# The bias of a small linear layer: a product of one row, or of 128 rows with 127 of them zero

## The chip, the core and the metric

The kernel runs on one core of one Trainium2 chip. The metric is the device time of one execution in microseconds (us). Five engines work side by side: TensorE (PE, matrix products, with its weight loads shown apart as PEld), VectorE (DVE), ScalarE (ACT), GpSimd (POOL) and SyncE (SP, which here issues DMAs). Each runs its own instructions in order and waits on semaphores for the others.

## The reference, cut to what matters

Four layers run one after the other; each adds attention(x) times silu(feed-forward(x)) to x. The change lies in the feed-forward part of layer 0, which is three blocks of two linear layers each:

```
h = x
for blk in range(3):
    y = qlora_linear(h, ..., biases[2*blk], ...)       # 128 -> 128, with a bias
    y = layernorm(y, ln_gamma[blk], ln_beta[blk])
    y = gelu(y)
    y = qlora_linear(y, ..., biases[2*blk+1], ...)
    h = y + h
```

There are 8 sequences of 512 tokens, each token a vector of 128 numbers. The bias of the first linear layer of a block is one row of 128 numbers that is added to every token.

## The kernel before, in words

Layer 0 works on chunks of two sequences (`CHUNKS` is 4, `B` is 2). Attention is cut into 64 units of 64 queries, 16 units in a chunk, and the loop over slots (`l0_slots`) interleaves them by hand: in a slot TensorE does the values of unit s-2 (`scratch,pt`, 16 matmuls of 128 rows), the scores of unit s (`mask_rest,identb`, then `kT,qx`, 16 matmuls of 32 rows), transposes of unit s-1 (`ident,p`, 8) and one of `ident,o`. A single-precision product stands in the trace as two MATMUL records, each with a weight load of its own.

The blocks of the feed-forward part are put into fixed slots between these (6 to 15 after a chunk's first unit). `block_in` makes the first linear layer of a block for one sequence: it writes the bias into a PSUM bank with a product, `mm(y, ones[0:1], fb_row[:, blk])`, whose contraction is one row long, and adds four products of 128 rows (`wf,nT` or `wf,hT`) to it. With 4 chunks, 2 sequences and 3 blocks there are 24 bias products. Then DVE takes the moments, POOL the reciprocal root, DVE normalizes, TensorE transposes (`ident,normed`), ACT does gelu, and `block_out` makes the second linear layer with one product of 128 rows and 512 columns (`scratch,wf`).

All of it is prepared in `layer0_prepare`: POOL fills constants in a chain (each fill waits for the one before), ACT and SP issue the loads, DVE makes the weights `wf0`, and `meet()` holds all five engines until every one of them has come there. SP then issues the remaining loads (`load_ahead`), for which DVE waits before the first unit of attention.

Of the kernel before, what the change touches and what calls it, by code (L numbers as in the profile page):

```python
# [14 lines left out]
P = 128  # L15
D = 128
# [29 lines left out]
class Kernel:  # L46
# [557 lines left out]
    def layer0_prepare(self):  # L604
        k, io = self, self.io
# [13 lines left out]
        k.A.dma_start(k.sc0[:, :, :], io["L0_scT"].rearrange("i d o -> d i o")).then_inc(*k.l0_products.up(16))  # L619
        k.A.dma_start(k.la0[:, :, :], io["L0_la"].rearrange("i r d -> r i d")).then_inc(*k.l0_products.up(16))  # L620
        k.A.dma_start(k.lb0[:, :, :], io["L0_lbT"].rearrange("i r o -> r i o")).then_inc(*k.l0_products.up(16))
        k.fb_row, k.fb_col = k.sb("fb_row", [1, 3, D]), k.sb("fb_col", [D, 6])
        k.ln_g0, k.ln_b0 = k.sb("ln_g0", [D, 3]), k.sb("ln_b0", [D, 3])
        k.load(k.fb_row[:, :, :], io["L0_fb"].rearrange("(j two) o -> two j o", two=2)[0:1], k.A)
        k.load(k.fb_col[:, :], io["L0_fbT"], k.A)
        k.load(k.ln_g0[:, :], io["L0_lngT"], k.A)
        k.load(k.ln_b0[:, :], io["L0_lnbT"], k.A)
# [93 lines left out]
    def l0_pe(self):  # L721
        k, T, W = self, self.T, 64
# [84 lines left out]
        def block_in(c, b, blk):  # L807
            h = k.hT[:, b * S:(b + 1) * S] if blk else k.nT0[c % 2][:, b, W:W + S]
            if blk:
                T.wait_ge(k.b0_h.sem, 6 * c + 2 * (blk - 1) + b + 1)  # L810
            else:
                T.wait_ge(k.l0_in.sem, 2 * c + b + 1)
            if blk == 0:
                if c <= 2:
                    k.after(T, k.l0_v, 4 * (c + 1) + 1 + b)
                if c == 3:
                    k.after(T, k.l0_x, 2 * (c - 1) + b + 1)
            y = k.bank(6 + b)
            k.mm(y, k.ones[0:1, :], k.fb_row[:, blk, :].unsqueeze(1).broadcast_to([1, 4, D]), stop=False)
            for t in range(TPB):  # L820
                m = k.mm(y[:, t * P:(t + 1) * P], h[:, t * P:(t + 1) * P], k.wf0[:, 2 * blk, :], start=False)
            m.then_inc(*k.b0_y.up())
# [37 lines left out]
        for s, due in k.l0_slots():  # L860
# [11 lines left out]
            for c in due(12):  # L872
                block_in(c, 0, 2)
# [26 lines left out]
            for c in due(9):  # L900
                block_in(c, 0, 1)
# [14 lines left out]
            for c in due(6):  # L916
                block_in(c, 0, 0)
                block_in(c, 1, 0)
# [2686 lines left out]
```

## Time and profile before

| | us |
|---|---|
| median of 3 runs | 3195.06 |
| lowest and highest run | 3188.94 and 3198.41 |
| span of the profiled execution, first to last instruction | 3186.6 |
| busy in that span: PE, DVE, ACT, POOL | 3070.1, 2384.5, 1831.2, 856.5 |

For the profiled execution its span is given, not a device time of its own; the runs' times also hold what lies around the span. The page of the profile shows shares over four layers with different limits, so a change in layer 0 is read from layer 0's stretch, which lies at about 14 to 529 us.

### The profile page before, as it was taken

The numbers are of one execution on the slowest core, as the hardware profiler recorded it, in microseconds if no ns is written. First come the engines' busy times: TensorE is split into PE (matmuls) and PEld (weight loads), VectorE is DVE, ScalarE is ACT, GpSimd is POOL, SyncE is SP. The second block draws the span as 40 slices with busy tenths as digits, with TensorE's granted clock in tenths as the row PEclk, the third lists the DMA queues.
The fourth block names the chain that finished last, engine by engine and source line by source line (L and its number), as shares of the span: only waits on it lengthen the run. The fifth ranks groups of instructions, "written<-read, shape, count | busy, mean of one in ns | idle before, by whom it ended". The sixth has DMA issues, their size and how long they took to land. (4 is left out here: it accounts for less than half of the span.)

```text
span 3186.6 us, 57933 instructions
## 1 busy us (share of the span) xinstructions
PE 3070.1 (96%) x20342; PEld 2412.7 (76%) x20342; DVE 2384.5 (75%) x5016; ACT 1831.2 (57%) x4246; POOL 856.5 (27%) x707
## 2 busy tenths in 40 slices
PE   6999998999999999997899999999999999999998
PEld 5777675666666678785778888888888888888887
DVE  5878776565566555556868888888888888888888
ACT  3455543654655444433756666666666666666666
POOL 2111101100100100002423344443434444343443
PEclk9999998999999999998999999999999999999999
DMA  2000101000000000003001100011100110000100
GB/s 56 2 5 36 45 27 50 1 1 1 1 1 1 1 1 1 1 1 81 1 1 23 23 9 16 21 23 23 23 9 16 21 23 23 10 23 14 23 1 27
DMA packets 43554, 53.08 MB, mean 17 GB/s; under 512 B 8645, under 2 KB 27272, under 8 KB 43272
## 3 DMA queue, kind: packets, MB, share of 16 engines
q1 hardware_dynamic: 39298, 47.02, 5.9%
q8 instruction: 168, 2.75, 0.4%
q10 hardware_dynamic: 3974, 2.37, 0.3%
q14 instruction: 114, 0.93, 0.1%
HBM read 38.63 MB, written 10.75 MB: 15 GB/s over the span
## 5 line engine op out<-in xcount | busy, mean ns | idle before, releaser
L75 PE MATMUL banks<-scratch 128*128 128x128 f32 (+3 forms) x3648 | 715.7, 325 | 11.5 <-ACT scratch L2999 8.9
L75 PEld LDWEIGHTS banks<-scratch 128*128 128x128 f32 x3648 | 482.9, 192 | 77.0 <-issue 60.3
L75 PE MATMUL banks<-lower 128*128 128x128 f32 (+2 forms) x2688 | 506.7, 354 | 1.2 <-DMA lower<-in_L_w2T 0.6
L75 PEld LDWEIGHTS banks<-lower 128*128 128x128 f32 (+1 forms) x2688 | 343.1, 193 | 165.9 <-issue 164.7
L75 PEld LDWEIGHTS banks<-scratch,tb 128*128 128x128 f32 x2560 | 356.6, 191 | 102.1 <-issue 61.7
L75 PE MATMUL banks<-scratch,tb 128*128 128x128 f32 x2560 | 368.5, 275 | 0.0
L3442 POOL TENSOR_TENSOR scratch<-scratch,aT 128x1024 f32<-128x1024 f32 x128 | 358.8, 2803 | 4.5 <-DVE aT L3264 4.5
L83 DVE SCALAR_TENSOR_TENSOR scratch<-scratch,tb 128x512 f32<-128x512 f32 (+3 forms) x512 | 340.1, 706 | 8.4
L3434 POOL TENSOR_TENSOR scratch<-backwards,nn 128x512 f32<-128x512 f32 x128 | 133.3, 1042 | 736.2 <-ACT nn L3354 736.2
L83 DVE SCALAR_TENSOR_TENSOR scratch<-tb,nn,banks 128x512 f32<-128x512 f32 (+3 forms) x512 | 267.8, 544 | 75.8 <-PE banks L75 71.7
L3264 DVE TENSOR_TENSOR aT<-banks,turn 64x1024 f32<-64x1024 f32 x256 | 312.9, 1222 | 5.7
L3377 ACT ACTIVATE scratch<-banks 128x384 f32<-128x384 f32 (+1 forms) x384 | 200.0, 521 | 182.9 <-PE banks L79 182.9
L75 PE MATMUL banks<-nT,w 128*128 128x512 f32 x544 | 282.1, 602 | 3.0 <-DVE aT L3264 1.6
L3368 ACT ACTIVATE scratch<-scratch,mn 128x512 f32<-128x512 f32 (+3 forms) x512 | 282.8, 566 | 0.4 <-DVE mn L3298 0.2
L3254 DVE TENSOR_TENSOR scratch<-banks,turn 128x512 f32<-128x512 f32 x256 | 176.5, 690 | 138.3 <-PE banks L75 137.1
L3298 DVE CUSTOM_DVE_ANT_0 scratch<-scratch,tb,coef 128x512 f32<-128x512 f32 (+3 forms) x512 | 261.8, 549 | 0.0
L75 PEld LDWEIGHTS banks<-minus_half,sT 128*128 128x128 f32 x2048 | 239.2, 192 | 2.0 <-ACT sT L3347 2.0
L75 PE MATMUL banks<-minus_half,sT 128*128 128x1 f32 x2048 | 236.4, 245 | 1.2 <-ACT sT L3343 1.2
L79 PEld LDWEIGHTS banks<-ident,scratch 128*128 128x128 f32 x1408 | 171.0, 141 | 72.2 <-issue 69.6
L1474 DVE TENSOR_TENSOR lower<-lower,banks 128x512 f32<-128x512 f32 x160 | 109.0, 686 | 155.7 <-ACT lower L1687 155.5
L79 PE MATMUL banks<-ident,scratch 128*128 128x128 f32 x1408 | 219.2, 273 | 2.1 <-ACT scratch L3368 1.4
L3360 ACT ACTIVATE scratch<-scratch 128x384 f32<-128x384 f32 (+1 forms) x384 | 215.4, 562 | 8.0 <-DVE scratch L83 6.4
(422 smaller groups left out, 4957.1 us busy)
## 6 DMA issues: line engine op xcount, KB each, us to landing
tb<-head_rows SPq DMA_DIRECT2D x32, 512.0 KB, 7.0
turn<-head_turns SPq DMA_DIRECT2D x64, 128.0 KB, 2.7
head_turns<-loads SPq DMA_DIRECT2D x16, 256.0 KB, 2.8
head_turns<-rotation SPq DMA_DIRECT2D x16, 256.0 KB, 3.2
xs<-in_x SPq DMA_DIRECT2D x8, 256.0 KB
w<-in_L_Wqk SPq DMA_DIRECT2D x16, 128.0 KB, 2.0
out<-xs SPq DMA_DIRECT2D x8, 256.0 KB, 2.3
lower<-in_L_w3T ACTq DMA_DIRECT2D x1, 1280.0 KB, 9.2
```

The costliest lines, as they stand in the source:

```text
L75: return self.T.matmul(out, lhsT, rhs, start=start, stop=stop, skip_group_check=True)
L79: return self.T.matmul(out, in_, self.ident[0:n, 0:n], start=start, stop=True, is_transpose=True, skip_group_check=True)
L83: return self.V.scalar_tensor_tensor(out, a, s, b, op0, op1)
L1474: V.tensor_tensor(k.hidden[:, e % 2, m, b * S:(b + 1) * S], k.gated_h[:, m, :], k.bank(2 * m + 1), ALU.mult).then_inc(*k.l1_hid[m].up())
L3254: V.tensor_tensor(t["qk"][:, i * S:(i + 1) * S], k.bank(2 + i), hd["turn"][:, 0, :], ALU.mult).then_inc(*(k.h_ck if i else k.h_cq).up())
L3264: x = V.tensor_tensor(k.sines[there, :].rearrange("p (i s) -> p i s", i=2), k.bank(2, 2)[here, :, :], hd["turn"][here, 1, :].unsqueeze(1). ...
L3298: x = V.tensor_tensor_reduce(y, y, view(hd["tb"][:, 2, i * P + 127:i * P + 128], [[-1, n]]), k.coef[:, h:h + 1], 3e38, ALU.add, ALU.min, t ...
L3360: A.activation(y, y, ACT.Ln, bias=1.0).then_inc(*k.h_ln.up())
L3368: x = A.activation(y, y, ACT.Exp, bias=t["mn"][:, i:i + 1], scale=-1.0, accum_out=t["sum"][:, i:i + 1])
L3377: A.activation(t["pt"][:, lo:hi], k.bank(7 if piece == 1 else 6)[:, 0:hi - lo], ACT.Identity).then_inc(*k.h_pt.up())
L3434: G.tensor_tensor(t["dk"][:, :, :], k.backwards[:, :].unsqueeze(1).broadcast_to([P, 4, P]), t["nn"][:, 4:8].unsqueeze(2).broadcast_to([P, ...
L3442: G.tensor_tensor(t["qk"], t["qk"], k.sines, ALU.add).then_inc(*k.h_rot.up())
```

## The change

The bias is written by a product over 128 rows. The weights are `first_row`, a matrix with ones in its first row and zeros below, and `fb_row` has the bias in its first row and zeros below, so that the sum is the same. POOL gets three fills more, and ACT waits for them before it issues the load of `fb_row`.

```
-        k.fb_row, k.fb_col = k.sb("fb_row", [1, 3, D]), k.sb("fb_col", [D, 6])
+        k.fb_row, k.fb_col = k.sb("fb_row", [P, 3, D]), k.sb("fb_col", [D, 6])
         k.ln_g0, k.ln_b0 = k.sb("ln_g0", [D, 3]), k.sb("ln_b0", [D, 3])
-        k.load(k.fb_row[:, :, :], io["L0_fb"].rearrange("(j two) o -> two j o", two=2)[0:1], k.A)
+        k.first_row = k.sb("first_row", [P, P])
+        k.fill(k.first_row[:, :], 0.0)
+        k.fill(k.first_row[0:1, :], 1.0)
+        k.fill(k.fb_row[:, :, :], 0.0)
+        k.A.wait_ge(k.pool.sem, k.pool.n)
+        k.load(k.fb_row[0:1, :, :], io["L0_fb"].rearrange("(j two) o -> two j o", two=2)[0:1], k.A)
...
-            k.mm(y, k.ones[0:1, :], k.fb_row[:, blk, :].unsqueeze(1).broadcast_to([1, 4, D]), stop=False)
+            k.mm(y, k.first_row[:, :], k.fb_row[:, blk, :].unsqueeze(1).broadcast_to([P, 4, D]), stop=False)
```

On TensorE, in the slot in which the first blocks of a chunk's two sequences begin, the rows stand as follows (`ident,p_1` are transposes of the attention, `scratch,pt_1` the values):

```order
 L79 MATMUL banks<-ident,p_1 128x128 [waits l0_oc,l0_exp]
 L79 MATMUL banks<-ident,p_1 128x128 x3
-L75 MATMUL banks<-fb_row,ones 128x512 [waits l0_v,l0_in]
+L75 MATMUL banks<-fb_row,first_row 128x512 [waits l0_v,l0_in]
 L75 MATMUL banks<-wf,nT_0 128x128 x4
-L75 MATMUL banks<-fb_row,ones 128x512 [waits l0_v,l0_in]
+L75 MATMUL banks<-fb_row,first_row 128x512 [waits l0_v,l0_in]
 L75 MATMUL banks<-wf,nT_0 128x128 x4
 L75 MATMUL banks<-scratch,pt_1 128x128 [waits l0_v,l0_pt]
```

Nothing has moved: the same product stands at the same place with the same waits, with other weights.

On POOL, in the chain of fills before `meet()` (`minus_half` is the last constant, `sel` the first mask of layer 0):

```order
 L97 AFFINE_SELECT identb<-identb 128x128 [waits pool_done]
 L93 MEMSET minus_half 128x16 [waits pool_done]
+L93 MEMSET first_row 128x128 [waits pool_done]
+L93 MEMSET first_row 1x128 [waits pool_done]
+L93 MEMSET fb_row 128x384 [waits pool_done]
 L93 MEMSET sel 128x256 [waits pool_done]
 L97 AFFINE_SELECT sel<-sel 32x256 [waits pool_done] x8
```

Everything that POOL does from `sel` to `meet()` now stands behind three more fills.

On ACT's queue, among the loads at the start:

```order
 L620 DMA loads<-in_L_la 32x6x128
 L621 DMA loads<-in_L_lbT 32x6x128
-L72 DMA fb_row<-in_L_fb 1x3x128
+L72 DMA fb_row<-in_L_fb 1x3x128 [waits pool_done]
 L72 DMA fb_col<-in_L_fbT 128x6
 L72 DMA ln_g<-in_L_lngT 128x3
```

The load of `fb_row` and the 19 issues behind it on ACT now wait for POOL.

## Rows read from the trace of the kernel before

**Rows 1.** The page's head.
```profile
span 3186.6 us, 57933 instructions
```

**Rows 2.** Windows: us, busy of PE, PEld, DVE, ACT, POOL, clock, DMA share, GB/s.
```profile
40.00:520.00 480.00, 456.93 (x3309) 340.54 (x3309) 367.12 (x947) 247.69 (x364) 47.99 (x89) 0.96 0.05 19
```

**Rows 3.** PE's waits, 40 to 520 us: total us, times, longest; first, last of five.
```profile
PE banks L75 <- ACT pt L1126: 5.7, 12, 0.7
...
PE banks L79 <- ACT p L1121: 2.4, 4, 0.8
```

**Rows 4.** The bias products by tile: duration in ns, least, median, greatest.
```profile
L75 PE MATMUL banks<-fb_row,ones x48: 587/692/1035, 79.2 to 491.3; 1*128 1x512 f32 x48
```

**Rows 5.** Timeline of PE, two bias products: start, us, what.
```profile
79.21 1.12 PE L75 MATMUL banks<-fb_row,ones 1*128 1x512 f32 x2
80.26 1.16 PE L75 MATMUL banks<-wf,nT 128*128 128x128 f32 x8
81.35 1.12 PE L75 MATMUL banks<-fb_row,ones 1*128 1x512 f32 x2
82.40 1.82 PE L75 MATMUL banks<-wf,nT 128*128 128x128 f32 x8
84.02 2.96 PE L75 MATMUL banks<-scratch,pt 128*128 128x128 f32 x16
86.81 0.59 PE L75 MATMUL banks<-mask_rest,identb 128*128 128x512 bf16 x2
```

**Rows 6.** Timeline of the weight loads (PEld) behind a bias product.
```profile
80.26 0.97 PEld L75 LDWEIGHTS banks<-wf,nT 128*128 128x128 f32 x8 [0.76 <-issue]
```

**Rows 7.** Timeline of PE, the last bias product's followers.
```profile
491.83 1.16 PE L75 MATMUL banks<-wf,hT 128*128 128x128 f32 x8
492.82 1.95 PE L75 MATMUL banks<-scratch,pt 128*128 128x128 f32 x16
494.61 0.38 PE L75 MATMUL banks<-mask_rest,identb 128*128 128x512 bf16 x1
```

**Rows 8.** Timeline, two products of 128 rows and 512 columns: PE, then a load.
```profile
504.91 1.88 PE L75 MATMUL banks<-scratch,wf 128*128 128x512 f32 x4
506.62 1.95 PE L75 MATMUL banks<-scratch,pt 128*128 128x128 f32 x16
...
505.34 0.19 PEld L75 LDWEIGHTS banks<-scratch,wf 128*128 128x128 f32 x1 [0.24 <-issue]
```

**Rows 9.** Timeline of the start: POOL's fills, the last work before `meet()`, and after.
```profile
2.55 0.11 POOL L93 MEMSET minus_half<- 128x16 f32 x1
2.72 0.31 POOL L93 MEMSET sel<- 128x256 f32 x1
...
12.89 0.52 POOL L93 MEMSET o<- 128x128 f32 x2
...
13.36 0.41 DVE L702 TENSOR_TENSOR wf<-wf,banks 128x256 f32<-128x256 f32 x1
14.08 0.87 DVE L973 BATCH_NORM_STATS2 bn<-xs 128x6 f32<-128x128 f32 x4 [0.30 <-PEq L69]
...
32.78 0.20 DVE L89 TENSOR_SCALAR rest<-rp 128x3 f32<-128x3 f32 x1 [1.74 <-DMA gate_w<-in_L_gr]
```

**Rows 10.** A PE wait behind a bias product (at 240.97 us): timeline of PE.
```profile
248.87 0.63 PE L79 MATMUL banks<-ident,p 128*128 128x128 f32 x4 [1.31 <-ACT scratch L1133]
```

**Rows 11.** Windows around bias products, columns as in the second group.
```profile
79.20:82.60 3.40, 3.40 (x14) 1.75 (x14) 2.52 (x10) 1.93 (x4) 0.00 (x0) 1.00 0.00 0
82.80:86.10 3.30, 3.30 (x17) 3.30 (x17) 1.36 (x10) 0.00 (x0) 2.29 (x6) 0.50 0.00 0
322.00:325.50 3.50, 3.50 (x16) 1.70 (x14) 3.13 (x10) 1.88 (x3) 0.00 (x0) 1.00 0.22 83
222.70:226.00 3.30, 3.30 (x14) 2.87 (x14) 2.38 (x10) 0.23 (x1) 0.00 (x0) 0.50 0.12 35
250.00:256.70 6.70, 6.70 (x28) 5.37 (x26) 2.50 (x11) 2.47 (x3) 1.95 (x4) 0.50 0.00 0
```

## The prediction

> **What bounds the kernel now.** I read the page first, then layer 0 alone, since the change touches nothing else. The page gives a span of 3186.6 us [rows 1]; the median of the runs shown is 3195.06 us, so 8.5 us lie between that span and the median. The terms below are differences worked out in the profiled execution, and I put them on the median.
>
> Layer 0's loop was read next as one window from 40 to 520 us: TensorE is busy for 456.93 of 480 us, DVE for 367.12, ACT for 247.69 [rows 2]. The reader is to see that TensorE is the limit and that nobody else is near. The list of its waits confirms it: five kinds, from 5.7 us for `pt` of ACT down to 2.4 us for `p` of ACT, 19.1 us in all [rows 3]. TensorE works through its order with small stops, and a microsecond taken out of its stream should come off the loop, except where the next stop is set by work that was not itself released by TensorE.
>
> Busy does not mean streaming at full rate, so I looked at single stretches. The bias product is 24 products, 48 matmul records, of 587 to 1035 ns [rows 4].
>
> **The change part by part.**
>
> *The 24 products.* The timeline starts the first bias product at 79.21, its four followers `wf,nT` (8 records) at 80.26, and the second bias product at 81.35 [rows 5]. A bias product thus holds the stream for 80.26 - 79.21 = 1.05 us. Two products of the same 512 columns with 128 rows, `scratch,wf` at 504.91, are followed at 506.62 by the next group: 1.71 us for two, 0.855 us for one [rows 8]. That is 0.195 us more for the product with one row. The trace shows why: the weight loads of `wf` come only at 80.26, together with their own first matmul, after 0.76 us without a load in which nothing was waited for [rows 6]; between products of 128 rows the next load starts at 505.34, while the product is still running, after a pause of 0.24 us [rows 8].
>
> Two costs lie beside the product. Eight records of 128 rows followed by 128 rows take half of the 16 records that go from 492.82 to 494.61, that is 0.895 us; the eight behind a bias product take 491.83 to 492.82, 0.99 us, since the first has to wait for its weights: 0.095 us [rows 7]. And the eight at 80.26 which stand between two bias products take 1.09 us instead of 0.99, so coming to a bias product costs another 0.10 us [rows 5, 7]. Together 0.195 + 0.095 + 0.10 = 0.39 us for a product, 24 x 0.39 = 9.4 us.
>
> A product of 128 rows whose weights are `first_row` has not been run, so I bound it: as costly as now (gain nothing), or as cheap as `scratch,wf` (0.39). I take the second, as that has the same rows, columns, type and kind of wait ahead of it. One of the 24 I take off: behind the product at 240.97 TensorE waits 1.31 us for ACT's copy [rows 10], so that saving only lengthens this wait. Term: -9.0 us.
>
> *The clock.* In three places TensorE's granted clock falls from 2.4 to 1.2 GHz on or just behind bias products. From 79.20 to 82.60 us TensorE was busy for all of 3.40 us, with two bias products, and from 82.80 to 86.10 the clock is 0.50; the same level stands at 222.70 to 226.00 and at 250.00 to 256.70 [rows 11]. What such a stretch costs is read from the same work at both levels: 8 records of `wf` take 1.62 us (82.40 to 84.02) against 0.99, the 16 of `scratch,pt` 2.79 (84.02 to 86.81) against 1.79 [rows 5, 7]; so 1.63 us for the first stretch, about the same for the second of that length, 3.2 for the third, twice as long. Before the first fall no engine kept TensorE waiting; what sets that work apart is that the product uses one row of the array. If a product of 128 rows counts as more work, these falls go. Bounds: 0 and 6.4 us. Against the full sum: the same sequence at 322.00 to 325.50 kept 1.00 [rows 11], so the fall is not certain either way; and the third has TensorE's 1.31 us wait right ahead of it [rows 10], which stays. I take the first two and half of the third. Term: -4.8 us.
>
> *The start.* POOL gets three fills. By a fill of 16 elements in a row at 0.11 us and of 256 at 0.31, with 0.06 us from one to the next (2.66 to 2.72) [rows 9], 128 elements cost 0.20 and 384 some 0.42: 0.26 + 0.26 + 0.48 = 1.0 us; the fill of one partition lies between 0.17 and 0.26, as short as the one of 16 or as long as its row. All of POOL's chain is later by that. Its last fill ends at 12.89 + 0.52 = 13.41, DVE's last work at 13.36 + 0.41 = 13.77, and `meet()` lets DVE go on at 14.08 [rows 9]. DVE covers 0.36 us; the rest, 0.65 us, delays `meet()`. From there it is handed on whole: SP issues its loads after `meet()`, and DVE stands 1.74 us at 32.78 for the last of them [rows 9]. ACT's load of `fb_row`, with its 19 issues behind, waits for POOL only until about 3.7 us and is covered by the ten microseconds up to `meet()`. Term: +0.65 us.
>
> *Given back.* A faster TensorE arrives earlier at stops that ACT or DVE set. Most of these were themselves released by TensorE a slot before and move along; I give back about a tenth of 13.8, between nothing and the whole 19.1 us of the list turned against it: +1.4 us.
>
> Sum: -9.0 - 4.8 + 0.65 + 1.4 = -11.8 us; 3195.06 - 11.8 = 3183 us.
>
> **What the Trainium skill would say.** The page "TensorE: Matmul & The Clock Gate" of the Trainium skill, in Part 3 on packing small matmuls, says that weight loads overlap running matmuls only when their row groups differ. By that rule no load would run ahead between products of 128 rows either, and the change would bring 3195.06 + 0.65 = 3195.7 us; the rows on `scratch,wf` speak against it [rows 8], and it is the rival "no gain" below. The same page of the Trainium skill, Part 1 on the clock gate, ties the clock to how busy the engine has been; by busy time alone the clock at 79.20 to 82.60 should have stayed [rows 11], and the term for the clock would be nothing.
>
> **The rivals.**
>
> *The clock does not follow the rows.* The 127 zero rows may add nothing that keeps the clock, or new falls come elsewhere for those that go. The stretch at 322.00, with the same two products and no fall [rows 11], speaks for chance more than for rows. Then -9.0 + 0.65 + 0.9 (a tenth given back) = -7.4: 3187.6 us.
>
> *No gain: the load does not run ahead for these weights.* It would have to be tied to something else than the number of rows, say to the wait in front of the product. Against it: `block_out` waits for gelu in front of its product just so. Then only the start is left: 3195.7 us.
>
> *More of the clock.* The runs lie up to 9.5 us apart, and the median may hold more falls than the profiled execution. With all three stretches gone and one or two more of 1.6 us each, 9.4 + 6.4 + 2.4 - 0.65 = 17.5: 3177.5 us.
>
> *Slower: TensorE runs into ACT.* TensorE, done sooner, stands in front of ACT's copies (`pt` and `scratch` [rows 3, 10]), and in these pauses the clock falls. A fall costs 1.6 to 3.2 us. To eat the 9.0 - 0.65 us of the products and then 9.6 us it takes 18 us, eleven short stretches in four chunks, where three stand now at these places. For it speaks the fall at 250.00, ahead of which TensorE had waited for ACT; against it that the price has to be paid in nearly every block.
>
> **How the numbers follow.** About 0.3% or 9.6 us is what a measurement of this kernel can tell from no change. Chances: the forecast 0.56 (3179 to 3186, likeliest 3183); more of the clock 0.08; the clock unaffected 0.24 (3187.6, from 3185 to 3190); no gain 0.07; slower 0.05. The forecast's range lies mostly beyond 3185.5, which is 0.3% faster: 0.85 of 0.56, with all of 0.08 and a fifth of 0.24, makes 0.60 for faster. Slower 0.05; the same 0.35. The range from 3176 to 3190 leaves out no gain, slower, and part of "more of the clock", under 0.2.
>
> **What would show it.** Products: in the new trace `wf` should start 0.86 us after a bias product, not 1.05, with loads that start before their matmul, and the eight records behind should take 0.9 us. Clock: no stretch at 1.2 GHz right behind two bias products; TensorE's mean clock over layer 0's loop above 0.96. Start: DVE's first moments at about 14.7 instead of 14.08. Given back: a list of TensorE's waits longer than 19.1 us by a microsecond or two. I am wrong if `wf`'s first load still comes with its own matmul, if the falls stay at the same number, or if the waits for ACT grow by more than five microseconds.

## The result and the profile after

| | before | after |
|---|---|---|
| median, 16 runs each | 3189.39 us (3183.44 to 3199.12) | 3181.69 us (3175.40 to 3189.54) |
| ratio, 95% interval | | 0.9975 (0.9965 to 0.9985) |
| the same again, 9 and 5 runs | 3191.41 us (3186.00 to 3194.82) | 3177.32 us (3175.24 to 3182.20) |
| ratio, 95% interval | | 0.9958 (0.9945 to 0.9972) |

The changed kernel is faster, by 7.7 us in the first set and by 14.1 us in the second; 11.8 us was forecast. The first set's median lies within the 0.3% that were set as the bound of "the same", the second's beyond it. In the experiments below, one run of l0_before (548.25 us) and one of l0_rows64 (535.38 us), each over 1.5% above the fastest of its kernel, are left out.

The page of the kernel after begins with a span that is longer than that of before [rows 1], as the execution that was profiled is the slowest of its 16:

```profile
span 3188.0 us, 57936 instructions
```

So layer 0 is read by itself. The bias products by tile, with least, median and greatest duration in ns, which answer to [rows 4]:

```profile
L75 PE MATMUL banks<-fb_row,first_row x48: 592/595/1061, 80.3 to 477.4; 128*128 128x512 f32 x48
```

The timeline of TensorE at the first two of them, which answers to [rows 5], and under it one weight load:

```profile
80.31 1.02 PE L75 MATMUL banks<-fb_row,first_row 128*128 128x512 f32 x2
81.17 1.05 PE L75 MATMUL banks<-wf,nT 128*128 128x128 f32 x8
82.06 1.02 PE L75 MATMUL banks<-fb_row,first_row 128*128 128x512 f32 x2
82.92 1.05 PE L75 MATMUL banks<-wf,nT 128*128 128x128 f32 x8
83.81 1.95 PE L75 MATMUL banks<-scratch,pt 128*128 128x128 f32 x16
85.60 0.59 PE L75 MATMUL banks<-mask_rest,identb 128*128 128x512 bf16 x2
...
80.74 0.19 PEld L75 LDWEIGHTS banks<-wf,nT 128*128 128x128 f32 x1 [0.24 <-issue]
```

The product now holds the stream for 81.17 - 80.31 = 0.86 us instead of 1.05, and the eight records behind it for 82.06 - 81.17 = 0.89 instead of 1.09. The load of `wf` starts at 80.74, while the product runs until 81.17. The 16 records of `scratch,pt` take 1.79 us, where they took 2.79 at the lower clock.

The windows of layer 0's loop, of the two stretches at these products, and of one stretch that is slow (columns as in [rows 2]; they answer to [rows 2, 11]):

```profile
40.00:520.00 480.00, 450.42 (x3334) 340.79 (x3334) 374.67 (x978) 249.21 (x367) 49.14 (x94) 0.97 0.06 20
80.30:83.70 3.40, 3.40 (x21) 2.44 (x20) 2.63 (x10) 2.02 (x4) 0.18 (x1) 1.00 0.00 0
83.70:87.10 3.40, 3.36 (x31) 2.73 (x31) 2.65 (x16) 0.00 (x0) 2.72 (x6) 1.00 0.00 0
241.00:244.30 3.30, 3.01 (x8) 2.00 (x9) 0.38 (x1) 2.50 (x4) 0.71 (x1) 0.50 0.02 5
```

Behind the first two products the clock stays at 2.4 GHz. Of the three places of [rows 11] only the third is slow still, for 3.4 us instead of 6.8; by the clock record of the traces, 33.8 us lay at 1.2 GHz between 50 us and the end of layer 0 (at 529.57 us) before, and 19.9 us lie there after (end at 516.88).

The waits of TensorE from 40 to 520 us (us in total, times, longest), which answer to [rows 3]:

```profile
PE banks L79 <- ACT scratch L1138: 5.7, 4, 2.1
PE banks L75 <- ACT pt L1131: 5.7, 12, 0.7
PE banks L79 <- DVE o L972: 4.0, 7, 1.0
PE banks L79 <- DVE normed L89: 3.9, 7, 0.6
PE banks L79 <- ACT p L1126: 2.2, 3, 0.8
PE banks L79 <- DVE aT L83: 0.5, 1, 0.5
```

22.0 us where 19.1 stood. But the window ends at 520 us, where the kernel before has 1.6 us of these waits still ahead (the seventh for `o`, and that for `aT`): up to the end of layer 0 it is 20.7 us before and 22.0 after. The wait that [rows 10] shows, behind the product at 240.97, has grown from 1.31 to 1.70 us, and the fall of the clock at 241.0 comes in it:

```profile
241.29 1.09 PE L79 MATMUL banks<-ident,p 128*128 128x128 f32 x4 [1.70 <-ACT scratch L1138]
```

And the start, which answers to [rows 9]: a copy and the last fill of POOL, and the first work of DVE behind `meet()`:

```profile
10.14 0.93 POOL L133 COPY mask_rest_first<-mask_rest 128x128 bf16<-128x128 bf16 x1
...
14.44 0.52 POOL L93 MEMSET o<- 128x128 f32 x2
...
15.31 0.29 DVE L978 BATCH_NORM_STATS2 bn<-xs 128x6 f32<-128x128 f32 x1 [1.87 <-PEq L69]
```

DVE now stands 1.87 us before `meet()` lets it go at 15.31, 1.23 us later than at 14.08. Layer 0's last addition is the surest mark of where the layer ends; here it is of before, then of after:

```profile
528.88 0.69 DVE L1037 TENSOR_TENSOR xs<-xs,banks 128x512 f32<-128x512 f32 x1 [0.48 <-PE banks L79]
```

```profile
516.19 0.69 DVE L1042 TENSOR_TENSOR xs<-xs,banks 128x512 f32<-128x512 f32 x1 [0.49 <-PE banks L79]
```

Layer 0 ends 12.7 us earlier, although it begins 1.2 us later. The rest of the same execution is 14 us longer, with nothing changed in it. The experiments take these two apart.

### The profile page after: what moved, and what is told of

Read it like the earlier page. It is cut to its first block and busy times, and to the rows that moved or that the text cites. A ratio compares the mean times of both kernels' runs of the same rounds, so it can differ in the third digit from the quotient of the medians.

```text
span 3188.0 us, 57936 instructions
## 1 busy us (share of the span) xinstructions
PE 3067.9 (96%) x20342; PEld 2419.3 (76%) x20342; DVE 2383.6 (75%) x5016; ACT 1830.3 (57%) x4246; POOL 856.8 (27%) x710
## 5 line engine op out<-in xcount | busy, mean ns | idle before, releaser
L3439 POOL TENSOR_TENSOR scratch<-backwards,nn 128x512 f32<-128x512 f32 x128 | 133.3, 1042 | 736.1 <-ACT nn L3359 736.1
```

Of the source, the lines that this page charges most:

```text
L3439: G.tensor_tensor(t["dk"][:, :, :], k.backwards[:, :].unsqueeze(1).broadcast_to([P, 4, P]), t["nn"][:, 4:8].unsqueeze(2).broadcast_to([P, ...
```

## Experiments

**Layer 0 alone.** The kernels whose name begins with l0 leave out layers 1 to 3 and store x after layer 0:

```
                         k.layer0_prepare()
                         k.layer0()
                     k.scope = with_layer1
-                    ...
+            for b in range(SEQS):
+                k.Y.dma_start(k.io["out"][b]..., k.xs[:, b * TPB:(b + 1) * TPB, :])
```

l0_before. 

> Layer 0 of the kernel before alone; layers 1 to 3 are left out, and the output is x after layer 0. It is the base for the runs beside it, since layers 1 to 3 vary by several us from one execution to the next. Both theories: about 540 us, with layer 0's last addition ending near 529 us, and about six stretches at 1.2 GHz between 50 and 520 us.

Measured: 537.36 us (535.87 to 540.43).

l0_after. 

> Layer 0 of the changed kernel alone, layers 1 to 3 left out. Theory 1 (the 128 rows hide the weight loads and keep the clock): 9 to 13 us below layer 0 of the kernel before, that is 9.0 for the products, 2 to 6 for the clock, less 1.2 for the later start and some given back. Theory 2 (only the products gain, the clock does not follow the rows): 7 to 8 us below, with as many stretches at 1.2 GHz. Theory 3 (most of it is given back in waits for ACT and DVE): 2 to 5 us below, and the waits of TensorE longer by that.

Measured: 525.49 us (524.08 to 527.51), 11.9 us less, and no run of the one reaches the other. That is theory 1's span, and theories 2 and 3 are out as to the size.

**64 rows.** The same gaps with more rows, to part the gaps from the clock:

```
-            k.mm(y, k.first_row[:, :], k.fb_row[:, blk, :]....broadcast_to([P, 4, D]), stop=False)
+            k.mm(y, k.first_row[0:64, :], k.fb_row[0:64, blk, :]....broadcast_to([64, 4, D]), stop=False)
```

l0_rows64. 

> Layer 0 alone, with the changed kernel's bias product over 64 rows instead of 128 (63 of them zero). Theory 1 (what stops the loads is that the number of rows differs from the neighbours' 128, and the clock follows the number of rows): the gaps of the one-row product come back, 1.05 us from the product to its followers, +9 us on layer 0 of the changed kernel, with no more stretches at 1.2 GHz than that one has. Rival (only a product of a single row is slow): 0.86 us to its followers, and the time of layer 0 of the changed kernel. Theory 2 on the clock: +9 us, and as many stretches at 1.2 GHz as layer 0 of the kernel before.

Measured: 529.30 us (527.42 to 532.99). The timeline of TensorE at the first two products, and at the last:

```profile
77.58 1.12 PE L75 MATMUL banks<-fb_row,first_row 64*128 64x512 f32 x2
78.64 1.16 PE L75 MATMUL banks<-wf,nT 128*128 128x128 f32 x8
79.72 1.12 PE L75 MATMUL banks<-fb_row,first_row 64*128 64x512 f32 x2
...
480.17 1.12 PE L75 MATMUL banks<-fb_row,first_row 64*128 64x512 f32 x2
```

1.06 and 1.08 us: the gaps of one row are all there. Still it is 8.1 us below the kernel with one row, and 3.8 us above that with 128. The profiles show why it is not 0 and 9 us, in the stretch from the first bias product to the last. Its ends, in l0_before and then in l0_after:

```profile
77.78 1.12 PE L75 MATMUL banks<-fb_row,ones 1*128 1x512 f32 x2
...
488.66 1.12 PE L75 MATMUL banks<-fb_row,ones 1*128 1x512 f32 x2
```

```profile
77.14 1.02 PE L75 MATMUL banks<-fb_row,first_row 128*128 128x512 f32 x2
...
474.06 1.02 PE L75 MATMUL banks<-fb_row,first_row 128*128 128x512 f32 x2
```

| from the first bias product to the last | 1 row | 64 rows | 128 rows |
|---|---|---|---|
| length, us | 410.88 | 402.59 | 396.92 |
| of it at 1.2 GHz, by the clock record | 23.9 | 10.2 | 10.2 |
| TensorE's waits in it | 15.3 | 13.6 | 16.8 |

From 1 to 64 rows the gaps stay, and 8.3 us go: 13.7 us less at 1.2 GHz, which at the price of [rows 5, 7] (1.63 us for 3.4) is 6.6 us, and 1.7 us of waits. From 64 to 128 rows the clock stays, and 5.7 us go: the gaps of 23 products are 9.0 us, and 3.2 us of that turn into waits. Behind the last product the kernel with 128 rows then loses 1.6 us to the one with 64 (39.7 us to layer 0's end against 38.1), with 9.4 us at 1.2 GHz there against 3.4. These are single executions.

**96 rows.** The same edit with 96.

l0_rows96. 

> Layer 0 of the changed kernel alone, with the bias product over 96 rows. If the gaps stand wherever the number of rows differs from the neighbours' 128: 1.05 us from the product to its followers, as with 64 rows, and the time of that kernel (530). Rival (only products of up to half the array have the gaps): 0.86 us to the followers and the time of 128 rows (525.5).

Measured: 527.19 us (523.18 to 528.48), which the runs do not part from 128 rows. The timeline does:

```profile
80.53 1.02 PE L75 MATMUL banks<-fb_row,first_row 96*128 96x512 f32 x2
81.39 1.06 PE L75 MATMUL banks<-wf,nT 128*128 128x128 f32 x8
82.28 1.02 PE L75 MATMUL banks<-fb_row,first_row 96*128 96x512 f32 x2
```

0.86 and 0.89 us: no gap. Its one profile has 20.5 us at 1.2 GHz between the first and the last product, twice what 128 rows have, though none behind the first two: how often the clock falls varies from one execution to the next. My reading that the gap comes with any other number of rows than the neighbours' falls; products of 1 and 64 rows among those of 128 have it, one of 96 does not. The Trainium skill has this on its page "TensorEngine Tiling (Array Packing)", under Key Properties: a change of tiling mode drains TensorE, and the row-tiled modes that it lists have 32 or 64 rows. The trace fits it, with 0.39 us for going there and back; that the mode changes here is not in the trace.

**Four products in place of one.** Each starts afresh, so the last one stands.

```
-            k.mm(y, ..., stop=False)
+            for _ in range(4):
+                k.mm(y, ..., stop=False)
```

l0_one_x4, on the kernel before. 

> Layer 0 of the kernel before alone, with every one-row bias product issued four times in a row (each time from the start, so that the last one stands): 72 products more. Theory A (the gaps stand only where the number of rows changes, between one-row and 128-row products): 0.86 us for each further one, 62 us more for the products. Rival (every one-row product has its gaps): 1.05 to 1.25 us each, 76 to 90 us more. On the clock, theory 1 (it follows the rows): stretches at 1.2 GHz at nearly all 18 places of the products, so that single one-row products take up to 1.7 us there, and 20 to 60 us on top of 62. Theory 2 (rows do not matter): as many such stretches as before, and about 62 us in all.

l0_full_x4, on the changed kernel. 

> Layer 0 of the changed kernel alone, with every bias product of 128 rows issued four times in a row. 72 products more of 0.86 us, 62 us of TensorE's stream. If what TensorE's stream gains or loses reaches the end of the layer: 58 to 62 us above layer 0 of the changed kernel (525.5), so 583 to 588 us. If waits for ACT and DVE give much of it back: 30 to 50 us. Theory 1 on the clock: no stretch at 1.2 GHz at the products, and so far below the same kernel with one row; theory 2: as many as that one.

Measured: 673.34 us (672.12 to 677.34) with one row, 583.91 us (581.24 to 586.71) with 128. The timeline of TensorE with one row, and two windows of it:

```profile
77.70 3.70 PE L75 MATMUL banks<-fb_row,ones 1*128 1x512 f32 x8
81.33 1.85 PE L75 MATMUL banks<-wf,nT 128*128 128x128 f32 x8
83.10 7.19 PE L75 MATMUL banks<-fb_row,ones 1*128 1x512 f32 x8
90.22 2.08 PE L75 MATMUL banks<-wf,nT 128*128 128x128 f32 x8
...
77.80:81.30 3.50, 3.50 (x8) 1.30 (x8) 1.26 (x2) 1.85 (x3) 0.00 (x0) 1.00 0.00 0
83.20:90.10 6.90, 6.90 (x8) 2.40 (x8) 1.17 (x8) 0.00 (x0) 1.87 (x4) 0.50 0.00 0
```

and with 128 rows:

```profile
80.77 3.60 PE L75 MATMUL banks<-fb_row,first_row 128*128 128x512 f32 x8
84.20 1.05 PE L75 MATMUL banks<-wf,nT 128*128 128x128 f32 x8
85.09 3.60 PE L75 MATMUL banks<-fb_row,first_row 128*128 128x512 f32 x8
88.53 1.05 PE L75 MATMUL banks<-wf,nT 128*128 128x128 f32 x8
...
85.20:88.50 3.30, 3.30 (x9) 1.42 (x8) 1.17 (x8) 0.00 (x0) 1.59 (x4) 1.00 0.00 0
```

The first four of one row take 3.63 us, 4 x 0.86 and the 0.19 us behind the last: theory A. The next four take 7.12 us, at 1.2 GHz, after a stretch in which TensorE was busy for 3.50 of 3.50 us. The same stream with 128 rows stays at 2.4 GHz and takes 3.44 us. Both kernels keep TensorE busy throughout, with equally many columns; what differs there is the rows, of which 127 are zeros, and the gaps. The gaps alone do not do it: with 64 rows they are all there, and in the profile the clock fell no more often than with 128. From 50 us to the end of layer 0 the kernel with one row has 188.9 us at 1.2 GHz and the other 21.2; at the price of [rows 5, 7] that is 80 of the 89 us between them, and 24 x 0.39 = 9.4 us are the gaps. That settles theory 1 against theory 2. It does not make the rows the only cause: 21.2 us at 1.2 GHz are left. The 128-row kernel lies 58.4 us above layer 0 of the changed kernel for 72 x 0.86 = 62 us of products: what is added to TensorE's stream reaches the end nearly whole.

**The start.** The three fills on DVE, which stands idle there until 9 us:

```
-        k.fill(k.first_row[:, :], 0.0)
+        k.step(k.V.memset(k.first_row[:, :], 0.0))
...
-        k.A.wait_ge(k.pool.sem, k.pool.n)
+        k.A.wait_ge(k.dve.sem, k.dve.n)
```

l0_dve. 

> Layer 0 of the changed kernel alone, with the three new fills on VectorE, which stands idle until 9 us, instead of on GpSimd; ACT waits for these. If the fills on GpSimd are what delays the start: first moments at 14.1 us instead of 15.3, and 1.2 us less than layer 0 of the changed kernel. Rival (something else delays the start): first moments stay near 15.3.

Measured: 523.65 us (523.41 to 527.24). DVE's first moments, of l0_dve and then of l0_after:

```profile
14.16 0.87 DVE L978 BATCH_NORM_STATS2 bn<-xs 128x6 f32<-128x128 f32 x4 [0.30 <-PEq L69]
```

```profile
14.72 0.88 DVE L978 BATCH_NORM_STATS2 bn<-xs 128x6 f32<-128x128 f32 x4 [0.68 <-PEq L69]
```

The fills are the cause of the later start. The 1.8 us between the medians lie within the spread of the runs; the trace gives 0.56 us.

**The attention's output over 128 rows**, with the fills on DVE: the two products of 64 rows get lower halves of zeros.

```
-        k.w0, k.wo0 = k.sb("w0", [D, 3, D]), k.sb("wo0", [64, 2, D])
+        k.w0, k.wo0 = k.sb("w0", [D, 3, D]), k.sb("wo0", [P, 2, D])
...
+        k.step(k.V.memset(k.wo0[64:128, :, :], 0.0))
+        k.step(k.V.memset(flat[64:128, 0:4096], 0.0))
...
-            k.oT0.append(flat[0:64, 2048 * j:2048 * j + 2048]...
+            k.oT0.append(flat[:, 2048 * j:2048 * j + 2048]...
```

l0_dve_wo. 

> Layer 0 alone, fills on VectorE, and the attention's output product (two products of 64 rows for each sequence and chunk) over 128 rows as well, with the lower 64 rows of both operands zero, filled by VectorE at the start. Eight pairs of products lose the gaps in front of and behind them, 0.39 us each, 3.1 us; if the reading of the gaps carries over, 2 to 3 us less than with the fills on VectorE alone (523.65). Rival (the output product does not set the end there, or the 2 to 4 us of fills delay the start): no change or more.

Measured: 522.92 us (517.86 to 523.90); the runs do not tell it from 523.65. The profiles do: from the first bias product to the last it is 391.7 us here and in dve_wo, and 396.6 to 397.0 us in l0_dve, l0_after and the two of the changed kernel. Of these 5.1 us, 3.4 us less at 1.2 GHz are 1.6 and shorter waits 1.1, which leaves 2.4 us for the gaps, of the 3.1 that were expected in the whole layer.

dve_wo, the same in the whole kernel. 

> The whole changed kernel with its new fills on VectorE and with the attention's output product over 128 rows, lower halves zero. Layer 0 alone gained 2.6 us by this against the changed kernel, so 2 to 4 us below the changed kernel run beside it, and 10 to 16 us below the kernel before; less than the spread of single runs, so it may not be told apart from the changed kernel.

Measured: 3175.56 us (3171.66 to 3178.17), against the kernel before 0.9951 (0.9938 to 0.9963). It lies 1.8 us below the changed kernel run beside it, with ranges that overlap: the lowest median of all, but not shown by the runs to be faster than the change itself.

**Whole kernels again**, for the time behind layer 0.

after_again. 

> The changed kernel once more, whole. Layer 0 should end near 517 us as in its first profile (529.6 in the kernel before). If layer 0's gain of 12 us stands in the whole kernel and the rest only varies: 8 to 13 us below the kernel before run beside it, with the end of layer 0 alike in both profiles of this kernel and the time from there to the end differing with the stretches at 1.2 GHz in layers 1 and 2. Rival (the earlier end of layer 0 costs the later layers something each time): 5 to 8 us below again, and the rest longer than the 2657 us that it took in the profile of before in both profiles.

before_again. 

> The kernel before once more, for a second profile. From layer 0's end to the end of the span its first profile took 2657.0 us, the changed kernel's two 2671.1 and 2664.4. If layers 1 and 2 only vary from one execution to the next: between 2655 and 2672 us, not below all profiles of the changed kernel. Rival (an earlier end of layer 0 costs them 7 to 14 us): 2655 to 2659 us again.

before_third. 

> The kernel before a third time, as the run beside it: between 2655 and 2672 us from layer 0's end to the end of the span if layers 1 and 2 only vary; 2655 to 2659 us if an earlier end of layer 0 is what makes them longer.

Measured: after_again 3177.32 us, 14.1 us less than the kernel before; the other two, one run each, 3192.63 and 3187.64 us. Layers 1 and 2, from layer 0's last addition to the loads of layer 3's heads, as one window in each profile. First three profiles of the kernel before (the first, before_again, before_third):

```profile
529.60:1483.50 953.90, 928.99 (x5290) 649.12 (x5290) 558.02 (x1042) 455.94 (x858) 85.83 (x91) 0.96 0.02 6
```

```profile
529.30:1486.40 957.10, 930.69 (x5290) 649.28 (x5290) 558.10 (x1042) 455.60 (x858) 85.80 (x91) 0.96 0.02 6
```

```profile
532.50:1482.60 950.10, 923.92 (x5290) 644.45 (x5290) 557.90 (x1042) 455.20 (x858) 85.72 (x91) 0.97 0.02 6
```

then the changed kernel, after_again and dve_wo:

```profile
516.90:1485.10 968.20, 942.03 (x5290) 659.51 (x5290) 557.93 (x1042) 455.77 (x858) 85.20 (x91) 0.95 0.02 6
```

```profile
516.40:1477.90 961.50, 935.85 (x5290) 654.89 (x5290) 557.96 (x1042) 455.68 (x858) 85.21 (x91) 0.95 0.02 6
```

```profile
506.00:1472.60 966.60, 939.76 (x5290) 657.14 (x5290) 557.95 (x1042) 455.57 (x858) 85.24 (x91) 0.95 0.02 6
```

The instructions are the same to the last one (5290 matmul records, 1042 of DVE, 858 of ACT), DVE and ACT are busy for the same time, and only TensorE differs, with its clock: 950 to 957 us before, 962 to 968 after. From layer 0's end to the end of the span it is 2657.0, 2659.9 and 2653.7 us against 2671.1, 2664.4 and 2669.5. Layers 1 and 2 vary by 7 us on either side by their stretches at 1.2 GHz, as expected; that the two sides do not overlap, with 2653.7 below the range expected, was not expected by the reading that they only vary, and speaks for its rival.

Some 5 of these 12 us arise in one place. Up to a product of `mask_first` 514 to 516 us behind layer 0's end the six do not part. In the 35 us from 510 us behind that end the clock is 0.90 in all three profiles of the kernel before, and 0.66, 0.80 and 0.66 in the others; here the first of each:

```profile
1039.60:1074.60 35.00, 32.58 (x211) 21.93 (x211) 20.73 (x46) 12.39 (x20) 10.84 (x15) 0.90 0.00 1
```

```profile
1026.90:1061.90 35.00, 32.69 (x164) 22.76 (x164) 15.16 (x32) 8.08 (x13) 9.52 (x14) 0.66 0.00 1
```

The same work there, from that product to the first of `mask_rest`, takes 16.0, 17.5 and 16.0 us before and 22.3, 19.7 and 22.4 us in the others. Why an earlier end of layer 0 should bring a longer stretch at 1.2 GHz there no run here shows. Six executions are few, and the two of the changed kernel were the slowest of their sets, so the cause stays open.

The single runs show how much of the gain hangs on this. For 28 whole runs of the kernel before (those beside the experiments and the last two here) and 21 of the changed kernel the mean granted clock is on record. At a clock of 0.975, 0.976, 0.977 and 0.978 the medians are 3194.29, 3190.89, 3188.32 and 3185.66 us before, and 3186.63, 3182.20, 3181.07 and 3177.41 us after. So 7 to 9 us stand at every clock, where the products less the later start and the waits would give some 7.5 us; what comes on top varies with the clock of the whole kernel. The kernel before varies by it too: its medians beside the other experiments were 3194.29 us (9 runs) and 3189.98 us (7 runs).

## Why the prediction came out as it did

*The products* were sized rightly: 0.39 us each on TensorE's stream, by the rows at 80.31. The load runs ahead as between products of 128 rows. The page "TensorE: Matmul & The Clock Gate" of the Trainium skill has in Part 3 the sentence that the prediction cites, by which only loads of other row groups run ahead of a matmul. By itself it does not fit here: the load of `wf` at 80.74 did, over all rows. But the same Part also lets a load run ahead into a background weight buffer, which the prediction left out; the trace is in keeping with that, and does not show which buffer was loaded.

*Given back* was sized rightly too: to the end of layer 0 TensorE's waits grew from 20.7 to 22.0 us, 1.3 us for the 1.4 that was taken, and the saving at 240.97 went into the wait behind it, as forecast. Against 64 rows more of it is lost, 3.2 of 9.0 us.

*The clock* was right in kind, but the term of 4.8 us was read from three falls at bias products, of the six that the trace has between the first product and the last (27.3 us). The others did not all stay: that at 96.4 us is gone, and that at 338.7 is half as long. And behind the last product the changed kernel is slower, for which the prediction had nothing. Four profiles of layer 0 stand on each side: before, before_again, before_third and l0_before; after, after_again, l0_after and l0_dve.

| us | before | after |
|---|---|---|
| first to last bias product | 410.9 to 414.6 | 396.6 to 397.0 |
| of it at 1.2 GHz | 23.9 to 34.1 | 10.2 |
| last bias product to layer 0's end | 36.8 to 38.8 | 39.6 to 39.9 |
| of it at 1.2 GHz | 0 to 6.6 | 9.3 to 9.7 |

From 50 us to layer 0's end the means are 31.6 and 19.7 us at 1.2 GHz. At the price of [rows 5, 7], 1.63 us for a stretch of 3.4, the difference is 5.7 us; from one pair of profiles to another it goes from 2 to 10 us. That 4.8 comes so near is in part luck. The rival in which the clock does not follow the rows had 0.24 and is refuted by the two kernels with four products. The Trainium skill's rule on the same page, Part 1, that the clock goes by how busy the engine is, is not enough for this trace: busy for all of 3.50 us, the one-row stream still fell.

*The start* was right: POOL's three fills take the 1.0 us that was worked out, and DVE's first moments come 0.58 us later in l0_after than in l0_before and 0.65 us later in after_again than in before_again (forecast 0.65). In the first profile of the whole kernel it is 1.23 us, where POOL's copy took 0.93 us.

*The sum* for layer 0 was -11.8; the mark at its end moved by -12.7 us, and layer 0 alone by -11.9. In the two profiles of the result, -9.4 for the products, -6.7 for the clock (33.8 and 19.9 us at 1.2 GHz), +1.1 for the start and +1.3 for the waits make -13.7, so 1.0 us stays without a cause. What the prediction did not have is that the unchanged layers 1 and 2 could take another time: I put layer 0's difference on the median whole. In the first set 7.7 of some 12 us arrive; that 14.1 arrive in the second goes with the clock of those runs (0.978 against 0.976 in the median), and is no merit of the sum. The rival **slower** had a mechanism that the traces show, at a smaller price: the three stretches at 1.2 GHz that are left between the first product and the last each begin in a wait for ACT's `scratch`, of 1.70, 2.05 and 1.78 us. **No gain** did not occur.

## What to carry to other kernels

A product with few rows in a stream of 128-row products can cost twice. With 1 row or 64, its weight loads and its neighbours' no longer hide (0.39 us here); with 1 row the clock fell as well, though the engine was busy without a pause. Filling the contraction up with zeros cost nothing on TensorE here, but look for where the fills stand: on an idle engine, and not ahead of a barrier. When a gain in one stage is put on the whole, run that stage alone; the rest can vary by more than the gain.

## What was not expected of the hardware

Four one-row products in a row took 3.63 us at 2.4 GHz, the next four 7.12 us at 1.2 GHz, with TensorE busy throughout; with 127 rows of zeros added they took 3.43 and 3.44 us.

POOL's copy of `mask_rest` took 0.93 us at 10.14, where it took 0.29 us in the kernel before, at 8.93, with DVE idle. When it began here, DVE was in a multiplication with two operands in SBUF:

```profile
9.96 0.96 DVE L700 TENSOR_TENSOR wf<-wf,loads 128x768 f32<-128x768 f32 x1
```

It ends at 10.92 and the copy at 11.07. In after_again, l0_rows96 and l0_full_x4 the copy began while DVE's instruction before that one ran, and took 0.50 to 0.60 us; there too it ended 0.14 or 0.15 us behind DVE's end. In l0_after it began at 9.89, ahead of DVE's at 9.96, and took 0.29 us. So a copy that began second was held until DVE's instruction had ended. The Trainium skill's page "SBUF — State Buffer", in the section on SBUF's two separate sides, has the two engines share a pair of ports that is held for a whole instruction; the rows agree. Here the cost came up when the chain on POOL was moved in time.
